# A transformer block on eight cores: DMA transpositions replaced by engine transposes and strided reads, with a reordered attention stage

## The diff under test

The DMA transpositions go. The normalised tile is transposed on TensorE (`pe_xT`) and copied out by ScalarE. Everything that went through DRAM (`s_n`, `s_n2`, the weight codes) is now transposed by VectorE in blocks of 32 by 32 words of 4 bytes before it is stored, and read back by four ordinary DMAs, one for every 32 partitions, in runs of 32 words (128 bytes). The value products stand three steps behind the scores instead of two, with four probability buffers per head instead of three, and rotate over three banks (0, 1, 7); the projections of the later pairs of heads have one bank (6) instead of two. The weight work is spread over the attention by the megabytes that it moves, over an estimated duration of each step, instead of by count. Four instead of sixteen of the absolute sums are made in the first stage, and in the attention every third is made by VectorE. The chunk buffers fall from 7 to 6.

```diff
-NB = 7
+NB = 6
-PBANK = (6, 7)
+def proj_bank(s, qk):
+    return 6 + qk if s == 0 else 6
+HBANK = (0, 1, 7)
-LN_ABS = 16
+LN_ABS = 4
+def abs_on_dve(w, r):
+    return w < 2 and r >= LN_ABS and r % 3 == 2
+MB = {"abs": 0.52, "code": 0.65, "mean": 0.0}
...
     def spent(s, qh, key):
-        us = 0.35
+        act, pe = 0.0, 0.2 + (17.0 / (len(keyss[(s, 0)]) + len(keyss[(s, 1)])) if s < 7 else 0.0)
...
+        return max(act, pe) + 0.2
...
-                while unit < min(len(units), len(units) * step // (every - 12)):
+                while unit < len(units) and moved + loads[unit] <= sum(loads) * now / (whole - 24.0):
...
-                if si >= 2:
-                    pv(s, qh, keys[si - 2])
+                if si >= 3:
+                    pv(s, qh, keys[si - 3])
...
-                              bank=SBANK[loc][ring[loc] % 2], ring=ring[loc] % 3)
+                              bank=SBANK[loc][ring[loc] % 2], ring=ring[loc] % 4)
...
# sync: loads of the first stage, and the reads that were transpositions
-            self.sp_loads(e, min(t + 1, LN_ABS))
+            self.sp_loads(e, max(0, min(t - 8, NB)))
...
-            e.dma_start(out=self.mg.rearrange("p (c t) -> p c t", c=4)[:, c:c + 1, :],
-                        in_=self.s_mg[:, 128 * c:128 * c + 128].rearrange("t (c p) -> t c p", c=1),
-                        transpose=True).then_inc(self.d["d_mgT"], 16)
+            self.sp_wT(e, self.mg, self.s_mg, q, "d_mgT")
...
-                e.dma_start(out=self.n2T[par].rearrange("p (c t) -> p c t", c=NO),
-                            in_=self.s_n2[128 * s:128 * s + 128, :].rearrange("t (c p) -> t c p", c=NO),
-                            transpose=True).then_inc(self.d["d_n2T%d" % par], 16)
+                n2v = self.s_n2.rearrange("(t b i) (w q k) -> t q i w b k", b=4, i=32, q=4, k=32)
+                for q in range(4):
+                    e.dma_start(out=self.n2T[par].bitcast(I32)[32 * q:32 * q + 32, :].rearrange("i (w b k) -> i w b k", b=4, k=32),
+                                in_=n2v[s, q]).then_inc(self.d["d_n2T%d" % par], 16)
...
+    def sp_wT(self, e, codes, stored, q, sem):
+        e.dma_start(out=codes.bitcast(I32)[32 * q:32 * q + 32, :].rearrange("i (c g k) -> i c g k", c=2, k=32),
+                    in_=stored.rearrange("(g i) (c q k) -> q i c g k", i=32, q=4, k=32)[q]).then_inc(self.d[sem], 16)
...
+    def pe_xT(self, e, t):
+        e.wait_ge(self.gp["gp_xb"], t + 1)
+        if t >= 2:
+            e.wait_ge(self.act["act_xT"], t - 1)
+        bank = self.P[4 + t % 2][:].bitcast(BF16)
+        for c in range(ND):
+            ins = e.transpose(bank[:, 128 * c:128 * c + 128], self.xb[t % 2][:, 128 * c:128 * c + 128], self.ident)
+        ins.then_inc(self.pe["pe_xT"], 1)
...
# scalar, first stage
+                e.wait_ge(self.pe["pe_xT"], t + 1)
+                e.copy(out=self.xnfm.rearrange("p (c t) -> p c t", c=ND)[:, :, 128 * t:128 * t + 128],
+                       in_=self.P[4 + t % 2][:].bitcast(BF16).rearrange("p (c t) -> p c t", c=ND)).then_inc(self.act["act_xT"], 1)
...
# vector, dve_quant (the first stage's tile and dve_code likewise)
+            for h in range(2):
+                own.inc(e.tensor_scalar(out=self.nq2.rearrange("t (c h p l) -> t h c p l", c=4, h=2, l=2)[:, h],
+                                        in0=hs[:, 2048 * hf:2048 * hf + 2048].rearrange("t (c p h l) -> t h c p l", c=4, h=2, l=2)[:, h],
+                                        scalar1=MAGIC, scalar2=None, op0=ALU.subtract))
+            own.settled(e)
...
-            e.tensor_scalar(out=self.n2b[hf].rearrange("t (c o p) -> t c o p", c=8, o=2),
-                            in0=hs[:, 2048 * hf:2048 * hf + 2048].rearrange("t (c p o) -> t c o p", c=8, o=2),
-                            scalar1=MAGIC, scalar2=None, op0=ALU.subtract).then_inc(self.dve["dve_n2b"], 1)
+            e.transpose(out=self.n2b[hf].bitcast(I32), in_=self.nq2.bitcast(I32)).then_inc(self.dve["dve_n2b"], 1)
...
+    def dve_abs(self, e, w, r):
+        n = CHUNK_N[("abs", w, r)]
+        self.chunk_landed(e, n)
+        if w > 0:
+            e.wait_ge(self.dve["dve_wsum"], w)
+        e.tensor_reduce(out=self.accs[:, r:r + 1], in_=self.wqb[n % NB], axis=AX.X, op=ALU.add,
+                        apply_absolute_value=True).then_inc(self.dve["dve_abs"], 1)
```

More of the change, by code:

```diff
@@ L13 @@
 F8 = mybir.dt.float8e4
+I32 = mybir.dt.int32
 AF = mybir.ActivationFunctionType
@@ L76, with abs_done @@
 N_EB = len(EB_COLS)
-LN_ABS = 16
+LN_ABS = 4
+def abs_on_dve(w, r):
+    return w < 2 and r >= LN_ABS and r % 3 == 2
+ABS_DONE = {}
+for _w in range(3):
+    for _r in range(32):
+        _on = abs_on_dve(_w, _r)
+        ABS_DONE[(_w, _r)] = 1 + sum(abs_on_dve(*wr) == _on for wr in ABS_DONE)
+def abs_done(w, on_dve):
+    return max((n for (w2, r), n in ABS_DONE.items() if w2 <= w and abs_on_dve(w2, r) == on_dve), default=0)
 def chunk_order():
@@ L115, in attn_order @@
     units, unit = attn_units(), 0
+    loads = [sum(MB[kind] for kind, *_ in group) for group in units]
+    moved = 0.0
     keyss = {(s, qh): sorted({k for loc in range(2) for k in PLAN[(head(s, loc), qh)]})
              for s in range(8) for qh in range(2)}
-    every = sum(len(k) for k in keyss.values())
-    step, projs, now = 0, 0, 0.0
+    projs, now = 0, 0.0
     def proj(s):
@@ L143, in spent @@
             if st is not None:
-                us += sum(0.17 + 0.00083 * (q1 - q0) for q0, q1, _ in st["exps"])
-        return us
+                act += sum(0.17 + 0.00083 * (q1 - q0) for q0, q1, _ in st["exps"])
+                pe += 0.06 + 0.00042 * (st["whi"] - st["wlo"])
+        return max(act, pe) + 0.2
+    whole = sum(spent(s, qh, key) for (s, qh), keys in keyss.items() for key in keys)
     for s in range(8):
@@ L156, in attn_order @@
                         order.append(("score", s, qh, loc) + key)
-                step, done = step + 1, done + 1
+                done += 1
                 now += spent(s, qh, key)
@@ L166, in attn_order @@
                     order.extend(units[unit])
+                    moved += loads[unit]
                     unit += 1
-                if si >= 2:
-                    pv(s, qh, keys[si - 2])
-            pv(s, qh, keys[-2])
-            pv(s, qh, keys[-1])
+                if si >= 3:
+                    pv(s, qh, keys[si - 3])
+            for key in keys[-3:]:
+                pv(s, qh, key)
             i = 2 * s + qh
@@ L226, in make_consts @@
     m01 = (np.arange(128)[:, None] <= np.arange(128)[None, :]).astype(BFNP)
-    return eb, m01
+    return eb, m01, np.eye(128).astype(BFNP)
 class Sig:
@@ L345, in memory @@
         self.wqk = [b(WK + 2048 * i, 2048) for i in range(2)]
-        self.p_sb = [[b(PB + 1536 * l + 512 * i, 512) for i in range(3)] for l in range(2)]
+        self.p_sb = [[b(PB + 2048 * l + 512 * i, 512) for i in range(4)] for l in range(2)]
         self.o_un = [f(OU + 4096 * l, 2048, 65) for l in range(2)]
@@ L383, in chunk_read @@
         kind, w, i = CHUNKS[n]
-        if kind == "abs":
-            e.wait_ge(self.act["act_abs"], 32 * w + i + 1)
+        if kind == "abs" and abs_on_dve(w, i):
+            e.wait_ge(self.dve["dve_abs"], ABS_DONE[(w, i)])
+        elif kind == "abs":
+            e.wait_ge(self.act["act_abs"], ABS_DONE[(w, i)])
         else:
@@ L396, in sync @@
         xv = self.x.rearrange("(t p) d -> t p d", p=128)
-        for t in range(4):
+        nv = self.s_n.rearrange("(t p) f -> t p f", p=128)
+        for t in range(2):
+            e.dma_start(out=self.xt[t], in_=xv[t]).then_inc(self.d["d_x%d" % t], 16)
+        e.dma_start(out=self.ident, in_=self.c_id[:]).then_inc(self.d["d_id"], 16)
+        for t in range(2, 4):
             e.dma_start(out=self.xt[t], in_=xv[t]).then_inc(self.d["d_x%d" % t], 16)
@@ L426, in sync @@
         e.wait_ge(self.pe["pe_pv"], self.N_PV)
-        e.dma_start(out=self.mu.rearrange("p (c t) -> p c t", c=4),
-                    in_=self.s_mu.rearrange("t (c p) -> t c p", c=4), transpose=True).then_inc(self.d["d_muT"], 16)
+        e.wait_ge(self.d["d_rbc"], 32 * 16)
+        for q in range(4):
+            self.sp_wT(e, self.mu, self.s_mu, q, "d_muT")
         self.sp_loads(e, N_ATTN + NB)
@@ L445, in sync @@
                 self.sp_codes_stored(e, 64 + 8 * (k + 1))
-                e.dma_start(out=self.md.rearrange("p (c t) -> p c t", c=16)[:, 4 * k:4 * k + 4, :],
-                            in_=self.s_md[:, 512 * k:512 * k + 512].rearrange("t (c p) -> t c p", c=4),
-                            transpose=True).then_inc(self.d["d_mdT"], 16)
+                mdv = self.s_md.rearrange("(s g i) (c q k) -> s q i c g k", s=4, i=32, q=4, k=32)
+                for q in range(4):
+                    e.dma_start(out=self.md.bitcast(I32)[32 * q:32 * q + 32, 2048 * k:2048 * k + 2048].rearrange("i (c g k) -> i c g k", c=2, k=32),
+                                in_=mdv[k, q]).then_inc(self.d["d_mdT"], 16)
             s = t - LAG + 1
@@ L485, in sp_codes @@
```

(89 more changed lines are left out.)

111 lines of the change are left out of this document (59 added, 52 removed).

## What the kernel has to compute

```python
xn = _layernorm(x)                                   # x: 8 x 2048 x 1024, f32
# attention: 16 heads of 64
q, k, v = split(xn @ w_in + b_in, 3)
scores = q @ k.T / 8 + slope[h] * (key - query)      # causal, -inf above the diagonal
a = softmax(scores) @ v @ w_out + b_out
# feed-forward, inner width 4096
_weight_quant(w): s = 1 / max(mean(abs(w)), 1e-5);  clip(round(w * s), -1, 1) / s
_act_quant(x):    s = 127 / max(max(abs(x), -1), 1e-5);  clip(round(x * s), -128, 127) / s
_bitlinear(x, w) = _act_quant(x) @ _weight_quant(w).T
f = _bitlinear(silu(_bitlinear(xn, w_gate)) * _bitlinear(xn, w_up), w_down)
y = x + a + f
```

## Baseline

| | |
|---|---|
| time, median of three runs | 1358.36 us (1353.92 to 1374.68) |
| profiled execution, its own time | 1357.66 us |
| its span, slowest core | 1356.1 us (cores 1319.9 to 1356.1) |
| busy in the span | TensorE 1171.7 us, VectorE 702.2, ScalarE 515.7, GpSimd 124.0 |
| layer norm and values, until the first score products | about 0 to 137 us |
| attention | about 137 to 600 us |
| output projection, until the first gate product | to 674 us |
| feed-forward, the last 12 down products from 1178 us on | 674 to 1344 us |
| share of the chain: `DMA ar<-w_gate`, `SPq L416`, `DMA ar<-s_rec` | 3%, 2%, 4% |

### Profiler output for the unedited kernel

How to read it: one execution, slowest core, us unless ns; L and a number is a source line. 1 busy time by engine, 2 the same in 40 slices (tenths; PEclk the granted TensorE clock), 3 DMA queues, 4 the chain that set the end, 5 groups by cost and what they waited for, 6 DMA issues and landing times.

```text
span 1356.1 us, 18785 instructions; the slowest of 8 cores (1319.9 to 1356.1 us)
## 1 busy us (share of the span) xinstructions
PE 1171.7 (86%) x5176; PEld 479.1 (35%) x5176; DVE 702.2 (52%) x1231; ACT 515.7 (38%) x941; POOL 124.0 (9%) x187
## 2 busy tenths in 40 slices
PE   1888778669859888395999999999999999999996
PEld 0323323223313222032344444444444444444442
DVE  4775444576756765421145568767758234512121
ACT  2666778659846767240165412211120111000000
POOL 3122020121121011000000000000000000000000
PEclk9989989979978987597999999999999999999998
DMA  9998954969975558979357535754518343387762
GB/s 192 243 225 225 237 129 130 270 178 273 297 199 153 174 168 144 148 125 216 156 147 224 197 105 139 192 173 142 155 62 219 80 109 109 53 212 178 209 183 83
DMA packets 232531, 232.32 MB, mean 171 GB/s; under 512 B 174704, under 2 KB 189424, under 8 KB 232432
## 3 DMA queue, kind: packets, MB, share of 16 engines
q1 hardware_dynamic: 197952, 176.31, 50.4%
q0 software_dynamic: 32176, 46.42, 15.0%
q10 hardware_dynamic: 2304, 8.39, 1.8%
HBM read 151.13 MB, written 50.46 MB: 149 GB/s over the span
## 4 chain that ended last, share of the span: by engine, by line
PE 61%; DMA 14%; DVE 8%; issue 7%; SPq 4%; ACT 4%; POOL 1%; DVEq 0%; ACTq 0%; POOLq 0%
PE pb L567 31%; PE pb L585 15%; PE pb L631 5%; PE pb L663 4%; DMA ar<-s_rec 4%; PE pb L647 3%; DMA ar<-w_gate 3%; DMA s_rec<-ar 3%; PE pb L548 2%; SPq L416 2%; ACT ar L752 2%; DMA ar<-ar 2%; DVE ar L803 1%; DVE ar L967 1%; DVE ar L846 1%
## 5 line engine op out<-in xcount | busy, mean ns | idle before, releaser
L567 PE MATMUL pb<-ar 128*128 128x512 fp8e4 x2048 | 443.2, 379 | 2.8 <-DVE ar L896 1.8
L752 ACT ACTIVATE ar<-pb,ar 128x512 bf16<-128x512 f32 (+3 forms) x522 | 264.4, 604 | 135.6 <-PE pb L647 133.1
L567 PEld LDWEIGHTS pb<-ar 128*128 128x128 bf16 x2048 | 200.1, 98 | 244.2 <-issue 3.5
L585 PE MATMUL pb<-ar 128*128 128x512 fp8e4 x1024 | 222.0, 379 | 3.1 <-DMA ar<-s_n 2.6
L663 PE MATMUL pb<-ar 128*65 128x512 bf16 (+3 forms) x502 | 148.6, 371 | 87.3 <-DVE ar L803 47.9
L727 ACT ACTIVATE ar<-pb,ar 128x512 f32<-128x512 f32 x128 | 88.0, 688 | 352.3 <-PE pb L567 352.3
L896 DVE SCALAR_TENSOR_TENSOR ar<-pb,ar 128x512 f32<-128x512 f32 x128 | 95.6, 749 | 165.9 <-PE pb L567 165.9
L585 PEld LDWEIGHTS pb<-ar 128*128 128x128 bf16 x1024 | 100.0, 98 | 124.6 <-issue 4.5
L631 PE MATMUL pb<-ar 128*128 128x512 bf16 x512 | 142.6, 408 | 0.0
L647 PE MATMUL pb<-ar 64*128 64x512 bf16 (+3 forms) x502 | 112.1, 370 | 14.9 <-ACT ar L752 10.6
L739 ACT ACTIVATE ar<-ar 128x1024 bf16<-128x1024 f32 x96 | 102.8, 1071 | 42.9 <-DMA ar<-w_gate 39.1
(11 more groups left out here) (80 smaller groups left out, 621.3 us busy)
## 6 DMA issues: line engine op xcount, KB each, us to landing
ar<-w_gate SPq DMA_DIRECT2D x64, 512.0 KB, 7.6
ar<-w_up SPq DMA_DIRECT2D x64, 512.0 KB, 5.4
ar<-w_down SPq DMA_DIRECT2D x64, 512.0 KB, 6.8
ar<-x SPq DMA_DIRECT2D x32, 512.0 KB, 6.0
s_n<-ar POOLq DMA_DIRECT2D x32, 512.0 KB, 5.0
ar<-s_rec POOLq DMA_DIRECT2D x32, 256.0 KB, 6.4
s_acc<-ar ACTq DMA_DIRECT2D x16, 512.0 KB, 6.0
ar<-s_acc SPq DMA_DIRECT2D x16, 512.0 KB, 5.9
```

What stands on the lines that cost most here:

```text
L567: ins = e.matmul(self.P[g % 6][:], self.nT[t % 4][:, 128 * c:128 * c + 128], codes[:, c // 2, c % 2, 512 * oc:512 * oc + 512], start=(c == ...
L585: ins = e.matmul(self.P[6 + half][:], self.n2T[s % 2][:, 128 * c:128 * c + 128], md[:, c // 2, c % 2, 512 * half:512 * half + 512], start= ...
L752: ins = e.activation(out=self.p_sb[loc][at["ring"]][:, q0 - 512 * j:q1 - 512 * j], in_=self.P[at["bank"]][0:128, q0 - st["wlo"]:q1 - st["w ...
```

## Expected

Up to the feed-forward part the kernel was taken as bound by waits across engines, behind it by TensorE. The terms gave 1358 - 95 + 32 = 1295 us, between 1235 and 1365.

## On the chip

New time over old: 1.0183, so slower.

| | before | after |
|---|---|---|
| time, median (range) | 1360.82 us (1353.92 to 1374.68) | 1383.62 us (1379.03 to 1387.11) |
| ratio to before, 95% interval | | 1.0183 (1.0124 to 1.0241) |
| span of the slowest core | 1356.1 us | 1385.6 us |
| first score product, median of eight cores | 136.9 us | 136.8 us |
| last score product, median | 574.2 us | 578.1 us |

The kernel became slower by 1.8%. Some executions are slower by some per cent, in the records with the cores of a die at a lower granted clock; every ratio leaves them out (of the four runs before, the one of 1374.68 us), and the times of the experiments are medians of the others. The five lower lines are starts of TensorE instructions in one profiled execution, read core by core.

What follows compares the result with a forecast made beforehand.

Steps and rivals of the forecast that it cites:

- the 95 us forecast ahead of the feed-forward part: Before the feed-forward part: 20 us from the first stage, about 65 from the attention, 10 from the last broadcast of reciprocals.
- The feed-forward products stay at 216 ns: Feed-forward part: each matmul keeps its 216 ns (166.09 us for 768).
- A third bank for the value products, one more step of distance and the lost transpositions return about 65 of the 85 us that TensorE waited for VectorE: Attention: TensorE's waits of 47.9 us for VectorE's evacuations and 37.4 us for its masks shrink by about 65 us.
- VectorE stays short of full: Attention: ScalarE and VectorE remain short of full while about 65 us of TensorE's waits are returned.
- 20 us from the first stage: Layer norm: twelve of sixteen absolute sums move into the attention, transposes go to TensorE; 20 us gained net of new copies.
- 10 us from the last broadcast: Last broadcast of reciprocals: it took 22.21 us beside the transposition of the up codes; 10 us of it go.
- The last down products lose 32 us to reads of 128 bytes: End of feed-forward: a tile's reads take 14 to 19 us against 13.8; twelve tiles lose up to 60 us, 32 taken.
- the 20 to 30 ns forecast for a whole packet: Down product reads: a small packet costs 20 to 30 ns, so 512 per engine cost 10 to 15 us.

## Looking back

### Why the prediction was wrong

It forecast 1295 us, faster by 5%; the kernel took 1384 us, slower by 1.8%. The main cause of the slowdown is a term that the prediction set to zero: the new layout makes TensorE read the weight codes, one byte each, at a step of 4 bytes instead of 2, and each of the 3,072 feed-forward products then takes 225 ns instead of 216, which is 28 us. With the step of 2 bytes put back alone the ratio to the kernel before fell from 1.0183 to 0.9963, and the feed-forward part of the median core from 712.5 to 686.2 us; with the other operand made contiguous instead nothing moved (710.9 us). With that step the kernel only draws level with the one before (1360.5 us). That it did not become faster is the other half: of the 95 us forecast ahead of the feed-forward part the median core won nothing, because TensorE still waited as long for VectorE as before, in other places.

- *The feed-forward products stay at 216 ns.* Wrong, and the cause of the slowdown. The forecast carried the 216 ns over from the kernel before and gave the new layout of the operands no cost.
- *A third bank for the value products, one more step of distance and the lost transpositions return about 65 of the 85 us that TensorE waited for VectorE.* Wrong, the largest miss. At those two places the waits did fall, from 85 to 29 us, but the third bank came from the projections, and these now waited 47 us for the same VectorE. All waits of TensorE in the attention: 105.0 us before and 105.6 us after on the slowest cores, 96.5 and 93.7 us on the median core. With two banks for the projections and one per head for the value products again, the projections no longer waited, the value products waited 62 us instead of 29, and the sum on the median core stayed at 90.7 us. The bank moved the waits; what TensorE waited for was a late VectorE, which the forecast took for a lack of buffers.
- *VectorE stays short of full.* True as a share, and no help: from 137 to 580 us VectorE was busy 59% before and 68% after. It also stood waiting for the broadcast reciprocals (37.9 us from 130 to 590 us before, 46.5 us after, on the slowest cores), and the change gave it 50 us more work in the attention. Without that wait the kernel took 1367.1 us (ratio 1.0016), without the added transposes and sums 1368.8 us (1.0031): each brought the gate products forward by 16 to 17 us. Some 80 us of TensorE's waits were left in either; their cause stays open.
- *20 us from the first stage.* Nothing came: the first score product starts at 137 us in both. The waits for weight chunks are gone from the chain, but a tile now goes round every 6.7 us through ScalarE's normalisation, VectorE's maximum, ScalarE's scaling and the new copy out of PSUM. The last tile is normalised 5.5 us earlier, and the value products of three tiles that now follow it, instead of two, use that up. This is read from the trace; no run tested it.
- *10 us from the last broadcast.* Right in size. TensorE's wait for it in the output projection, 14.2 us on the slowest core and 8.5 us in the mean of the cores, is gone on all of them, and the slowest core's gate products start 17 us earlier. In the program and the trace the reason is an order: the reads of the up codes now wait until this broadcast has landed (606.6 us, first read issued at 606.7 us), while the transposition ran beside it before; no run tested this alone. The median core gains nothing in all, since its last value product comes 6 us later (581.5 instead of 575.9 us).
- *The last down products lose 32 us to reads of 128 bytes.* Right in kind, too large: twelve tiles took 181 us instead of 173 on the slowest core, a loss of 8 us, and 178 us on the median core, a loss of 5 us. The four reads of the slowest core's last tile took 12.0 us from the first issue to the last landing, less than the tile's 14.4 us of products; in runs of 2 KB they took 7.6 us. With longer runs the gaps went, and 13 us of the whole feed-forward part. The 233,472 packets that the longer runs saved took about 2,570 us of engine time over 16 engines ((0.521 x 1385.6 - 0.411 x 1365.7) x 16), 11 ns each, so cutting a run short costs less than the 20 to 30 ns forecast for a whole packet. The Trainium skill's page "DMA: Bandwidth & Descriptors" gives in "Measured (HBM→SBUF, 128 partitions, SWDGE, issued from GpSimd)" about 10.5 ns a packet, but as the floor of a whole 4 KB transfer divided by its 64 packets; that is not the engine time of an added packet, and no run here tests it.

The forecast's -95 us ahead of the gate products was -17 us on the slowest core and +0.6 us on the median one; its +32 us behind them was +44 us on the median core. That these two lie close is luck: 26 us of the 44 went with the step of 2 bytes, which the forecast did not contain, and 13 us with longer runs, in separate runs; both together were not tried.

### What to carry to other kernels

When an engine waits in several places for the same other engine, add up all these waits before counting one of them as a gain: here a bank moved from one place to another moved the wait with it, while less work for the late engine, or one wait less, shortened the sum. When a change alters the layout of a matmul operand, look up the step in bytes at which TensorE will read the moving side, and weigh nanoseconds per product times the number of products against what the layout saves. A wait that leaves the chain pays only as far as the next path through the same stage is shorter: the first stage lost all its waits for weight chunks, and the first score product still started at 137 us.

### What the runs showed of the hardware

A moving operand of one byte per element read at a step of 4 bytes cost 225 ns a product of 128x512 against 216 ns at 2 bytes, at a granted clock of 1.00; a two-byte stationary operand at a step of 4 bytes cost nothing measurable (226 ns with and 225 ns without contiguous tokens, the codes at 4 bytes). VectorE's transposes of 32 by 32 words took 445 ns for 128x256 words, 711 ns for 128x512 and 1,246 ns for 128x1024.
